# Splitting a head's turned probabilities with one operation on each engine instead of two

## The chip, the cores and the metric

The kernel runs on the 8 cores of one Trainium2 chip. Each core works on one tile of 128 query rows (batch 2 x 512 rows) and shares nothing with the others but the weights it reads. The metric is the device time of the slowest core in microseconds (us).

## The reference

Two transformer layers, float32, on x (2 x 512 x 1024) and a context (2 x 1024 x 1024). Layer norms stand ahead of each part.

```
x = x + fake_quant(layernorm(x)) @ fake_quant(context)
x = x + base_linear(layernorm(x)) + top-2-of-8 LoRA experts
q = rmsnorm(layernorm(x) @ Wq.T), 32 heads of 128
k, v = context @ Wk.T (rmsnorm), context @ Wv.T, 8 key/value heads
x = x + softmax(q @ k.T / sqrt(128) + mask) @ v @ Wo.T
x = x + gated low-rank experts (64 experts of rank 8, top 16)
```

The change lies in the attention: between the softmax of a head, 128 x 1024 probabilities in float32, and its product with the values.

## The kernel before

Every float32 matrix is split into a high half (float16 of the value) and a low half (float16 of what is left), and each product is three float16 passes on TensorE (high x high, high x low, low x high). ScalarE makes the high half, VectorE the low one. This holds for the weights, which stream in through a ring of five stages (`high(q)`, L456, and `low(q)`, L633, for the piece q), and for everything that TensorE has turned.

The order of work on each engine is written out by hand, and the engines meet at counting semaphores. The first part (to some 238 us) makes the values, keys and queries in "units" of 24 matmuls; the last three units are spread over heads 0 to 3 (`LATE_CHUNKS`), and VectorE and ScalarE work on them in heads 2 to 9 (`LATE_READ`, `LATE_TURNED`). Then follow 32 heads t, in 8 groups g of four (i is the place in the group). For each head the engines do, in this order:

- TensorE: the scores of head t + 3 (6 matmuls of 512 columns, L1105, after the mask of two heads earlier), the turn of head t (`turn`, 8 transposes of 128 x 128 float32 into banks 3 and 4, L1120), then 12 matmuls: half of the values' product of the group before (`weigh`, L1134, at i = 0 and 1) or one half of the output projection's share (`share`, L987, at i = 2 and 3). In head 30 and after head 31 the last group's value product is done in halves (`weigh_half`, L1147).
- ScalarE: the exponential of head t + 2 (L542), at i = 2 the high half of the group's values (`value_high`, L550), the division of head t + 1 (L555), the high half of head t's turned probabilities (L597, two operations of 4 blocks, one for each bank), the high halves of one or two weight pieces.
- VectorE: one reciprocal (L849), at i = 1 mostly a division (L854), at i = 2 the low half of the values (`value_low`, L859), at i = 3 and 0 the addition of a share (`share_add`, L866), the mask and row maximum of head t + 3 (`add_mask`, L841, 1024 columns over two banks), the low half of head t's turned probabilities (L904, two operations), the low halves of the weight pieces. Head 13 has the router's small split besides.

Three semaphores tie the turned probabilities together, each counted twice a head: `p_turned` (TensorE has filled a bank), `p_hi` (ScalarE has copied it), `p_lo` (VectorE has subtracted). The first four transposes of head t wait for the first `p_lo` of head t - 1, the last four for the second one. `weigh` waits for `p_lo` of its four heads, and the mask of head t for `p_turned` of head t - 4, whose place in the ring of probabilities it takes. SyncE issues the weight loads in order; the load of piece q waits for the low half of piece q - 5.

Of the kernel before, what the change touches and what calls it, by code (L numbers as in the profile page):

```python
# [9 lines left out]
ALU = mybir.AluOpType  # L10
ACT = mybir.ActivationFunctionType
# [3 lines left out]
P = 128  # L15
# [5 lines left out]
KT = KV // P  # L21
QT = S // P
NH, NG = 32, 8
HG = NH // NG
# [61 lines left out]
for g in range(NG):  # L86
    for c in range(PIECES):
        t = (3, 3, 4, 5)[c] if g == 0 else HG * g + c + max(3 - g, 0)
# [6 lines left out]
RING_E = 4  # L95
# [11 lines left out]
ONE_TURN = 18  # L107
# [37 lines left out]
def build(nc, x, ctx_kn, ctx_t, mask, quant, wblk, wra, lora_b, bias, normw, wqr, keys_t, out):  # L145
    with ExitStack() as mem:
        def sem(name):
            return mem.enter_context(nc.semaphore(name))

        def sb(name, shape, dt):  # L150
            return mem.enter_context(nc.sbuf_tensor(name, shape, dt))
# [27 lines left out]
        pt = [[c_mem[:, (2 * b + l) * BLK:(2 * b + l + 1) * BLK].rearrange("p (k n) -> p k n", k=KT)  # L179
               for l in range(2)] for b in range(2)]  # L180
# [4 lines left out]
        prob = [w_mem[:, 1, r // 2, :].bitcast(F32)[:, r % 2 * KV:(r % 2 + 1) * KV] for r in range(RING_E)]  # L185
# [10 lines left out]
        ident = sb("ident", [P, P], F32)  # L196
# [33 lines left out]
        psum = mem.enter_context(nc.psum_tensor("psum", [P, 8, W512], F32))  # L230
        bank = [psum[:, i, :] for i in range(8)]
# [2 lines left out]
        col_bank, prod_bank, low_bank = [bank[3], bank[4]], [bank[5], bank[6]], bank[7]  # L234
        c1_turned_bank = bank[5].bitcast(BF16).rearrange("p (k n) -> p k n", k=KT)

        turn_bank, share_bank = [bank[3], bank[4]], [bank[7], bank[2]]

        def value_bank(g, half=0):

# [36 lines left out]
        turned, t_hi, t_lo = sem("turned"), sem("t_hi"), sem("t_lo")  # L277
# [10 lines left out]
        p_turned, p_hi, p_lo = sem("p_turned"), sem("p_hi"), sem("p_lo")  # L288
# [79 lines left out]
        with nc.Block() as block:  # L368
# [81 lines left out]
            def _(act):  # L450
# [131 lines left out]
                for t in range(TILES):  # L582
                    g, i = t // HG, t % HG
                    if AHEAD <= t + 2 < TILES:
                        exp(t + 2)
                    if i == 2 and g >= 1:
                        value_high(g - 1)
                    if AHEAD <= t + 2 <= TILES and not DIVIDED_BY_DVE[t + 1]:
                        divide(t + 1)
                    if t == ROUTER_WITH:  # L590
                        act.wait_ge(router_in, 32)
                        nc.scalar.activation(wq_s[0][:, :], wq[:, :], ACT.Copy, scale=WSC).then_inc(wq_hi, 1)
                    if i == 0 and g >= 2:
                        act.wait_ge(o_done, g - 1)
                    for c in range(2):
                        act.wait_ge(p_turned, 2 * t + c + 1)
                        nc.scalar.activation(pt[g % 2][0][:, 4 * c:4 * c + 4, i * P:(i + 1) * P],  # L597
                                             turn_bank[c].rearrange("p (k n) -> p k n", k=4), ACT.Copy).then_inc(p_hi, 1)
                    if t == TILES - 1:
                        value_high(NG - 1, 0)  # L600
                    if t in LATE_READ:
                        unit(LATE_READ[t])
                    if t in LATE_TURNED:
                        turned_high(LATE_TURNED[t])
                    for q in SPLIT_WITH.get(t, ()):
                        high(q)
# [21 lines left out]
            def _(dve):  # L628
# [205 lines left out]
                def add_mask(t):  # L834

                    r = t % RING_E
                    if t >= RING_E:
                        dve.wait_ge(p_turned, 2 * (t - RING_E + 1))
                    dve.wait_ge(scored, t + 1)
                    dve.sem_inc(gate, 1)  # L840
                    nc.vector.tensor_tensor_reduce(  # L841
                        out=prob[r].rearrange("p (n w) -> p n w", n=2), in0=psum[:, score_bank(t):score_bank(t) + 2, :],
                        in1=maskt[:, :].rearrange("p (n w) -> p n w", n=2), scale=-1.0, scalar=BIG,
                        op0=ALU.add, op1=ALU.min, accum_out=stat[:, 0, r:r + 1]).then_inc(masked, 1)
# [38 lines left out]
                for t in range(TILES):  # L883
                    g, i = t // HG, t % HG
                    if AHEAD <= t + 2 < TILES:
                        invert(t + 2)
                        if DIVIDED_BY_DVE[t + 2]:
                            divide(t + 2)
                    if i == 2 and g >= 1:
                        value_low(g - 1)  # L890
                    if i == 0 and g >= 2:
                        share_add(g - 2, 1)
                    if i == 3 and g >= 1:
                        share_add(g - 1, 0)
                    if t + AHEAD < TILES:
                        add_mask(t + AHEAD)
                    if t == ROUTER_WITH:
                        dve.wait_ge(wq_hi, 1)
                        nc.vector.scalar_tensor_tensor(wq_s[1][:, :], wq[:, :], WSC, wq_s[0][:, :],
                                                       ALU.mult, ALU.subtract).then_inc(wq_lo, 1)  # L900
                    for c in range(2):
                        part = [p[:, 4 * c:4 * c + 4, i * P:(i + 1) * P] for p in pt[g % 2]]
                        dve.wait_ge(p_hi, 2 * t + c + 1)
                        nc.vector.tensor_tensor(part[1], turn_bank[c].rearrange("p (k n) -> p k n", k=4), part[0],  # L904
                                                ALU.subtract).then_inc(p_lo, 1)
                    if t == TILES - 1:
                        value_low(NG - 1, 0)
                    if t in LATE_READ:
                        unit(LATE_READ[t])
                    if t in LATE_TURNED:  # L910
                        turned_low(LATE_TURNED[t])
                    for q in SPLIT_WITH.get(t, ()):
                        low(q)
# [67 lines left out]
            def _(pe):  # L981
# [128 lines left out]
                def turn(t):  # L1110
                    by_dve = DIVIDED_BY_DVE[t]
                    pe.wait_ge(normed[by_dve], DIVIDED_BY_DVE[:t + 1].count(by_dve))
                    for c in range(2):
                        if t:
                            pe.wait_ge(p_lo, 2 * t + c - 1)
                        else:
                            pe.wait_ge(t_lo, ONE_TURN)
                        for j in range(4):
                            k = 4 * c + j
                            ins = nc.tensor.transpose(turn_bank[c][:, j * P:(j + 1) * P], prob[t % RING_E][:, k * P:(k + 1) * P],  # L1120
                                                      ident[:, :])
                        ins.then_inc(p_turned, 1)

                def weigh(g, quarter):

                    if quarter == 0:
                        if g:
                            pe.wait_ge(share_used, 2 * g)
                        else:
                            pe.wait_ge(unit_used, NU - 1)  # L1130
                        pe.wait_ge(p_lo, 2 * HG * (g + 1))
                    for k in (2 * quarter, 2 * quarter + 1):
                        for l, r in PASSES:
                            ins = nc.tensor.matmul(value_bank(g), v[l][:, g // HG, k, g % HG * P:(g % HG + 1) * P],  # L1134
                                                   pt[g % 2][r][:, k, :], start=(k == 0 and (l, r) == PASSES[0]),
                                                   stop=(k == KT - 1 and (l, r) == PASSES[-1]))
                    if quarter == 3:
                        ins.then_inc(o_done, 1)

                def weigh_half(half):  # L1140

                    g, cols = NG - 1, value_columns(NG - 1, half)
                    pe.wait_ge(masked, TILES - 1)
                    pe.wait_ge(p_lo, 2 * HG * g + HG * (half + 1))
                    for k in range(KT):
                        for l, r in PASSES:
                            ins = nc.tensor.matmul(value_bank(g, half)[:, cols], v[l][:, g // HG, k, g % HG * P:(g % HG + 1) * P],  # L1147
                                                   pt[g % 2][r][:, k, cols], start=(k == 0 and (l, r) == PASSES[0]),
                                                   stop=(k == KT - 1 and (l, r) == PASSES[-1]))
                    ins.then_inc(o_done, 1)  # L1150
# [31 lines left out]
                for t in range(TILES):  # L1182
                    g, i = t // HG, t % HG
# [48 lines left out]
                for c in range(2):  # L1232
                    pe.wait_ge(h_lo, 5 + c)
                    ins = rq_pass(0, 1, range(4 * c, 4 * c + 4))
# [88 lines left out]
```

## Time and profile before

| | before |
|---|---|
| median of 3 runs | 429.85 us (429.51 to 430.48) |
| profiled execution | 430.89 us |
| its span on the slowest core (core 4) | 429.1 us; the cores 426.1 to 429.1 |
| granted TensorE clock by core | 0.992 to 1.000 |
| busy share PE / PEld / DVE / ACT / POOL | 97 / 51 / 83 / 63 / 1% |
| HBM read | 61.45 MB, 144 GB/s over the span |

PE is TensorE's matmuls, PEld its weight loads, which run beside them, DVE is VectorE, ACT ScalarE, POOL GpSimd. The span is the time from the first to the last instruction of a core; the profiled execution's own time has a little around it. In a timeline, a row is a run of like instructions: its start in us from the beginning of the span, its length, the engine, the line, and in brackets how long the engine stood idle ahead of it and what released it. Matmuls are pipelined, so the length of a row of matmuls reaches into the next row.

### The profile page before, as it was taken

What the parts mean: (1) busy time and instruction counts of PE and PEld (TensorE: products, weight loads), DVE (VectorE), ACT (ScalarE), POOL (GpSimd) and SP (SyncE); (2) the same over time, 40 slices, a digit from 0 to 9 for tenths busy, and PEclk for the clock granted to TensorE, in tenths of its full rate; (3) what the DMA queues carried; (4) which work ended last, traced back from release to release, by engine and by line L of the source; (5) the groups of instructions that cost most, each with busy time, mean ns of one, the idle gap of its engine ahead of it and who ended that gap; (6) DMA issues with size and microseconds to landing.
All of it is one profiled execution on the core that took longest, in us unless ns stands there. A gap on an engine that the chain in (4) does not pass through costs nothing.

```text
span 429.1 us, 6116 instructions; the slowest of 8 cores (426.1 to 429.1 us)
## 1 busy us (share of the span) xinstructions
PE 417.4 (97%) x2186; PEld 217.9 (51%) x2187; DVE 355.3 (83%) x774; ACT 271.6 (63%) x531; POOL 3.4 (1%) x11
## 2 busy tenths in 40 slices
PE   6899999999999999999999999999999999999996
PEld 2344444454455445555445555554555555556564
DVE  2567998891599999799995989999999988997983
ACT  3536866242346654666636868889888888886720
POOL 1000000000000000000000000000000000000100
PEclk9699999999999999999999999999999999999999
DMA  7955999371726666477760341454454334434701
GB/s 160 343 183 125 317 247 274 99 197 70 171 76 176 200 172 175 124 164 196 183 183 7 98 99 37 117 141 127 120 152 135 107 99 113 130 100 124 218 5 49
DMA packets 18350, 62.36 MB, mean 145 GB/s; under 512 B 2320, under 2 KB 2704, under 8 KB 18320
## 3 DMA queue, kind: packets, MB, share of 16 engines
q1 hardware_dynamic: 18320, 61.98, 52.7%
q8 instruction: 17, 0.28, 0.3%
q14 instruction: 13, 0.11, 0.1%
HBM read 61.45 MB, written 0.52 MB: 144 GB/s over the span
## 4 chain that ended last, share of the span: by engine, by line
PE 88%; DVE 7%; DMA 2%; issue 1%; SPq 0%; ACT 0%; DVEq 0%
PE psum L1028 48%; PE psum L987 14%; PE psum L1105 9%; PE psum L1134 7%; PE psum L1120 6%; DMA v_mem<-in_ctx_t 2%; PE psum L1039 2%; PE psum L1147 1%; DVE w_mem L633 1%; DVE c_mem L904 1%; DVE w_mem L841 1%; PE psum L1059 1%; PE psum L1001 1%; DVE k_mem L633 1%; DVE xa L866 0%
## 5 line engine op out<-in xcount | busy, mean ns | idle before, releaser
L1028 PE MATMUL psum<-w_mem,c_mem 128*128 128x512 f16 x768 | 172.8, 384 | 3.7 <-DVE w_mem L814 3.0
L1028 PEld LDWEIGHTS psum<-w_mem,c_mem 128*128 128x128 f16 x768 | 75.4, 99 | 94.2 <-issue 4.0
L633 DVE SCALAR_TENSOR_TENSOR w_mem<-stage,w_mem 128x1024 f16<-128x1024 f32 x86 | 102.6, 1219 | 3.6 <-ACT w_mem L456 3.0
L456 ACT ACTIVATE w_mem<-stage 128x1024 f16<-128x1024 f32 x86 | 88.5, 1068 | 5.0 <-DMA stage<-in_wblk 4.9
L503 ACT ACTIVATE junk<-psum 128x128 bf16<-128x128 f32 x96 | 25.2, 280 | 51.4 <-PE psum L1028 51.4
L597 ACT ACTIVATE c_mem<-psum 128x512 f16<-128x512 f32 x64 | 34.7, 596 | 21.4 <-PE psum L1120 21.4
L1105 PE MATMUL psum<-k_mem,q_mem 128*128 128x512 f16 x192 | 46.7, 379 | 0.4 <-DVE stat L841 0.3
L841 DVE CUSTOM_DVE_ANT_0 w_mem<-psum,maskt 128x1024 f32<-128x1024 f32 x32 | 39.0, 1220 | 7.7 <-PE psum L1105 4.7
L987 PE MATMUL psum<-w_mem,h_mem 128*128 128x512 f16 x192 | 43.9, 379 | 1.5 <-DVE h_mem L859 0.7
L1028 PE MATMUL psum<-w_mem,ht 128*128 128x512 f16 x192 | 42.9, 379 | 0.0
L904 DVE TENSOR_TENSOR c_mem<-psum,c_mem 128x512 f16<-128x512 f32 x64 | 41.1, 683 | 1.0 <-ACT c_mem L597 0.9
L542 ACT ACTIVATE w_mem<-w_mem,stat 128x1024 f32<-128x1024 f32 x32 | 36.9, 1154 | 3.7 <-DVE stat L841 3.7
L1134 PE MATMUL psum<-c_mem,v_mem 128*128 128x512 f16 x168 | 38.5, 379 | 0.0
L494 ACT ACTIVATE v_mem<-psum 128x512 f16<-128x512 f32 x16 | 9.5, 592 | 38.5 <-PE psum L1028 38.5
L1120 PE MATMUL psum<-ident,w_mem 128*128 128x128 f32 x256 | 33.2, 273 | 0.0
L1120 PEld LDWEIGHTS psum<-ident,w_mem 128*128 128x128 f32 x256 | 29.9, 140 | 6.2
L1105 PEld LDWEIGHTS psum<-k_mem,q_mem 128*128 128x128 f16 x192 | 18.6, 98 | 21.7 <-DVE stat L841 0.6
L1028 PEld LDWEIGHTS psum<-w_mem,ht 128*128 128x128 f16 x192 | 18.8, 98 | 21.1
L987 PEld LDWEIGHTS psum<-w_mem,h_mem 128*128 128x128 f16 x192 | 18.6, 98 | 21.4 <-issue 2.4
L555 ACT ACTIVATE w_mem<-w_mem,stat 128x1024 f32<-128x1024 f32 x25 | 28.7, 1149 | 0.0
L704 DVE SCALAR_TENSOR_TENSOR v_mem<-psum,v_mem 128x512 f16<-128x512 f32 x16 | 11.0, 686 | 18.3 <-ACT v_mem L494 18.3
L1134 PEld LDWEIGHTS psum<-c_mem,v_mem 128*128 128x128 f16 x168 | 16.4, 98 | 16.7
(156 smaller groups left out, 384.2 us busy)
## 6 DMA issues: line engine op xcount, KB each, us to landing
stage<-in_wblk SPq DMA_DIRECT2D x94, 512.0 KB, 5.2
k_mem<-in_ctx_kn SPq DMA_DIRECT2D x8, 512.0 KB, 6.7
v_mem<-in_ctx_t SPq DMA_DIRECT2D x6, 512.0 KB, 8.5
v_mem<-in_ctx_t SPq DMA_DIRECT2D x4, 256.0 KB, 7.8
stage<-in_wblk SPq DMA_DIRECT2D x4, 256.0 KB, 8.7
stage<-in_wra SPq DMA_DIRECT2D x1, 544.0 KB, 7.0
xa<-in_x SPq DMA_DIRECT2D x1, 512.0 KB, 9.9
stage<-in_lora_b SPq DMA_DIRECT2D x1, 512.0 KB, 6.0
```

Of the source, the lines that this page charges most:

```text
L456: nc.scalar.activation(parts(q, 0), staged(q), ACT.Copy, scale=WSC).then_inc(w_hi, 1)
L542: nc.scalar.activation(prob[r], prob[r], ACT.Exp, bias=stat[:, 0, r:r + 1], scale=-1.0, accum_out=stat[:, 1, r:r + 1]).then_inc(exped, 1)
L555: nc.scalar.activation(prob[r], prob[r], ACT.Copy, scale=stat[:, 2, r:r + 1]).then_inc(normed[0], 1)
L597: nc.scalar.activation(pt[g % 2][0][:, 4 * c:4 * c + 4, i * P:(i + 1) * P], turn_bank[c].rearrange("p (k n) -> p k n", k=4), ACT.Copy).the ...
L633: nc.vector.scalar_tensor_tensor(parts(q, 1), staged(q), WSC, parts(q, 0), ALU.mult, ALU.subtract)\
L841: nc.vector.tensor_tensor_reduce(out=prob[r].rearrange("p (n w) -> p n w", n=2), in0=psum[:, score_bank(t):score_bank(t) + 2, :], in1=mask ...
L904: nc.vector.tensor_tensor(part[1], turn_bank[c].rearrange("p (k n) -> p k n", k=4), part[0], ALU.subtract).then_inc(p_lo, 1)
L987: ins = nc.tensor.matmul(dst, left[k][l], right[k][r], start=(first and k == 0 and (l, r) == PASSES[0]), stop=(last and k == n - 1 and (l, ...
L1028: ins = nc.tensor.matmul(bank[u % UNIT_BANKS], left, w[r][:, k, :], start=(k == 0 and (l, r) == PASSES[0]), stop=(k == KC - 1 and (l, r) = ...
L1105: ins = nc.tensor.matmul(bank[score_bank(t) + n], qt[l][:, t, :], kt[r][:, g, n * W512:(n + 1) * W512], start=((l, r) == PASSES[0]), stop= ...
L1120: ins = nc.tensor.transpose(turn_bank[c][:, j * P:(j + 1) * P], prob[t % RING_E][:, k * P:(k + 1) * P], ident[:, :])
L1134: ins = nc.tensor.matmul(value_bank(g), v[l][:, g // HG, k, g % HG * P:(g % HG + 1) * P], pt[g % 2][r][:, k, :], start=(k == 0 and (l, r) ...
```

## The change

A head's turned probabilities are split by one ScalarE operation over both banks (128 x 1024) and one VectorE operation, and `p_turned`, `p_hi` and `p_lo` are counted once a head. The eight transposes wait once, for the whole split of the head before, and signal once, after the eighth. The counts that others wait for are halved accordingly. Nothing else is moved.

```diff
-        turn_bank, share_bank = [bank[3], bank[4]], [bank[7], bank[2]]
+        share_bank = [bank[7], bank[2]]
+        turn_banks = psum[:, 3:5, :].rearrange("p b (k n) -> p (b k) n", k=4)
...
-                    for c in range(2):
-                        act.wait_ge(p_turned, 2 * t + c + 1)
-                        nc.scalar.activation(pt[g % 2][0][:, 4 * c:4 * c + 4, i * P:(i + 1) * P],
-                                             turn_bank[c].rearrange("p (k n) -> p k n", k=4), ACT.Copy).then_inc(p_hi, 1)
+                    act.wait_ge(p_turned, t + 1)
+                    nc.scalar.activation(pt[g % 2][0][:, :, i * P:(i + 1) * P], turn_banks, ACT.Copy).then_inc(p_hi, 1)
...
-                        dve.wait_ge(p_turned, 2 * (t - RING_E + 1))
+                        dve.wait_ge(p_turned, t - RING_E + 1)
...
-                    for c in range(2):
-                        part = [p[:, 4 * c:4 * c + 4, i * P:(i + 1) * P] for p in pt[g % 2]]
-                        dve.wait_ge(p_hi, 2 * t + c + 1)
-                        nc.vector.tensor_tensor(part[1], turn_bank[c].rearrange("p (k n) -> p k n", k=4), part[0],
-                                                ALU.subtract).then_inc(p_lo, 1)
+                    part = [p[:, :, i * P:(i + 1) * P] for p in pt[g % 2]]
+                    dve.wait_ge(p_hi, t + 1)
+                    nc.vector.tensor_tensor(part[1], turn_banks, part[0], ALU.subtract).then_inc(p_lo, 1)
...
-                    for c in range(2):
-                        if t:
-                            pe.wait_ge(p_lo, 2 * t + c - 1)
-                        else:
-                            pe.wait_ge(t_lo, ONE_TURN)
-                        for j in range(4):
-                            k = 4 * c + j
-                            ins = nc.tensor.transpose(turn_bank[c][:, j * P:(j + 1) * P], prob[t % RING_E][:, k * P:(k + 1) * P],
-                                                      ident[:, :])
-                        ins.then_inc(p_turned, 1)
+                    if t:
+                        pe.wait_ge(p_lo, t)
+                    else:
+                        pe.wait_ge(t_lo, ONE_TURN)
+                    for k in range(KT):
+                        ins = nc.tensor.transpose(turn_banks[:, k, :], prob[t % RING_E][:, k * P:(k + 1) * P], ident[:, :])
+                    ins.then_inc(p_turned, 1)
...
-                        pe.wait_ge(p_lo, 2 * HG * (g + 1))
+                        pe.wait_ge(p_lo, HG * (g + 1))
...
-                    pe.wait_ge(p_lo, 2 * HG * g + HG * (half + 1))
+                    pe.wait_ge(p_lo, HG * g + HG // 2 * (half + 1))
```

## Rows read from the trace of the kernel before

**Rows 1.** The page, busy us of each engine (share of the span) and instructions.

```profile
PE 417.4 (97%) x2186; PEld 217.9 (51%) x2187; DVE 355.3 (83%) x774; ACT 271.6 (63%) x531; POOL 3.4 (1%) x11
```

**Rows 2.** Waits of TensorE, 238 to 410 us: total, times, longest us.

```profile
PE psum L987 <- DVE h_mem L859: 0.7, 1, 0.7
PE psum L987 <- issue: 0.6, 1, 0.6
PE psum L1105 <- DVE stat L841: 0.3, 1, 0.3
```

**Rows 3.** Busy time by stretch: PE, PEld, DVE, ACT, POOL; PEclk, DMA share, GB/s.

```profile
336.00:355.00 19.00, 19.00 (x106) 10.62 (x105) 17.31 (x29) 16.18 (x25) 0.00 (x0) 1.00 0.38 112
```

**Rows 4.** Timeline of head 15: start, us, engine, line, operation.

```profile
320.78 1.04 PE L1120 MATMUL psum<-ident,w_mem 128*128 128x128 f32 x8
...
321.12 1.23 DVE L841 CUSTOM_DVE_ANT_0 w_mem<-psum,maskt 128x1024 f32<-128x1024 f32 x1 [0.19 <-issue]
...
321.42 1.08 ACT L597 ACTIVATE c_mem<-psum 128x512 f16<-128x512 f32 x2 [0.87 <-PE psum L1120]
...
321.65 2.75 PE L987 MATMUL psum<-w_mem,h_mem 128*128 128x512 f16 x12
...
322.27 1.28 DVE L904 TENSOR_TENSOR c_mem<-psum,c_mem 128x512 f16<-128x512 f32 x2
...
322.38 1.06 ACT L456 ACTIVATE w_mem<-stage 128x1024 f16<-128x1024 f32 x1
...
323.48 1.23 DVE L633 SCALAR_TENSOR_TENSOR w_mem<-stage,w_mem 128x1024 f16<-128x1024 f32 x1
...
325.54 1.04 PE L1120 MATMUL psum<-ident,w_mem 128*128 128x128 f32 x8
```

**Rows 5.** Groups by line and form on ScalarE: count, busy us, mean ns.

```profile
L542 ACT ACTIVATE w_mem<-w_mem,stat 128x1024 f32<-128x1024 f32 x32 | 36.9, 1154 | 3.7 <-DVE stat L841 3.7
...
L597 ACT ACTIVATE c_mem<-psum 128x512 f16<-128x512 f32 x64 | 34.7, 596 | 21.4 <-PE psum L1120 21.4
...
L526 ACT ACTIVATE k_mem<-psum 128x1024 bf16<-128x1024 bf16 x1 | 1.0, 1015 | 0.0
```

**Rows 6.** Timeline at heads 17 and 18.

```profile
334.61 0.69 DVE L859 TENSOR_TENSOR h_mem<-psum,h_mem 128x512 f16<-128x512 f32 x1 [0.31 <-ACT h_mem L550]
...
335.93 2.75 PE L987 MATMUL psum<-w_mem,h_mem 128*128 128x512 f16 x12
```

**Rows 7.** Timeline, heads 3 to 6.

```profile
259.03 1.09 ACT L597 ACTIVATE c_mem<-psum 128x512 f16<-128x512 f32 x2 [1.78 <-PE psum L1120]
...
259.88 1.28 DVE L904 TENSOR_TENSOR c_mem<-psum,c_mem 128x512 f16<-128x512 f32 x2
...
274.49 1.47 PE L1105 MATMUL psum<-k_mem,q_mem 128*128 128x512 f16 x6 [0.34 <-DVE stat L841]
```

**Rows 8.** Timeline, heads 8 to 14.

```profile
286.87 1.08 ACT L597 ACTIVATE c_mem<-psum 128x512 f16<-128x512 f32 x2 [0.63 <-PE psum L1120]
...
287.66 1.28 DVE L904 TENSOR_TENSOR c_mem<-psum,c_mem 128x512 f16<-128x512 f32 x2
...
294.58 0.98 PEld L1105 LDWEIGHTS psum<-k_mem,q_mem 128*128 128x128 f16 x6 [0.53 <-DVE q_mem L696]
...
316.87 2.29 PEld L987 LDWEIGHTS psum<-w_mem,h_mem 128*128 128x128 f16 x12 [0.35 <-issue]
```

**Rows 9.** Timeline, heads 29 to 31 and the last share.

```profile
387.42 1.07 ACT L597 ACTIVATE c_mem<-psum 128x512 f16<-128x512 f32 x2
...
389.56 1.04 PE L1120 MATMUL psum<-ident,w_mem 128*128 128x128 f32 x8
...
396.28 1.08 ACT L597 ACTIVATE c_mem<-psum 128x512 f16<-128x512 f32 x2 [3.06 <-PE psum L1120]
...
396.91 1.29 DVE L904 TENSOR_TENSOR c_mem<-psum,c_mem 128x512 f16<-128x512 f32 x2 [0.37 <-ACT c_mem L597]
...
404.25 2.33 PEld L987 LDWEIGHTS psum<-w_mem,h_mem 128*128 128x128 f16 x12 [0.26 <-issue]
```

## The prediction

> **What bounds the kernel now.** I read the page's shares first, then the waits on each engine, the busy time by stretch, and last the timeline head by head. TensorE is busy 97% of the span, VectorE 83%, ScalarE 63% [rows 1]. Between 238 and 410 us, which holds the 32 attention heads, TensorE waits only three times with its releaser named, 1.6 us together, and each time behind VectorE's work or with no releaser seen [rows 2]. In a plain stretch of four heads (336 to 355 us) TensorE is busy 19.00 of 19.00 us and VectorE 17.31 [rows 3]: TensorE sets the pace, VectorE has 1.69 / 4 = 0.42 us to spare a head. So a saving on ScalarE or VectorE is worth nothing in such a stretch, and a delay costs nothing until it passes the slack. What decides is the few places where VectorE's chain already reaches TensorE.
>
> One plain head shows the order of things [rows 4]. Call T the start of its turn on TensorE (320.78). The eight transposes take 0.87 us (to 321.65), so four take 0.43. ScalarE starts its first copy at T + 0.64, which is 0.21 after the fourth transpose. VectorE does the mask from T + 0.34 and reaches the split at T + 1.49, when ScalarE's first half is already there (T + 0.64 + 0.60). The next turn is at T + 4.76.
>
> **What the change costs, part by part.** First the durations. A ScalarE copy takes 596 ns [rows 5] and the pair 1.08; it holds the engine 0.96 us (321.42 to 322.38). The VectorE pair lasts 1.28 us and holds the engine 1.21 us (322.27 to 323.48), while one operation of 1024 columns over two banks, the mask, holds it 1.15 us (321.12 to 322.27) [rows 4]. I take one split of 1024 to save VectorE 0.07 us and to last 1.21 us; bounds 1.15 and 1.28, the mask's hold and the pair's length. For ScalarE no row shows a 1024-column f32 copy out of two banks. The nearest is the 1024-column bf16 copy out of one bank, 1015 ns [rows 5]: I take 1.02 us. Lower bound 0.96 (the hold of the pair), upper bound 1.15 from the exponential of 1024 columns, 1154 ns [rows 5]. ScalarE so saves about 0.05 us a head.
>
> Now the chain of a head. The one signal comes after the eighth transpose: + 0.43 us, ScalarE starts at T + 1.07. VectorE may begin only when the whole copy is there: T + 1.07 + 1.02 + 0.04 = T + 2.13, against T + 1.49 when it is on time. The 0.04 is the step from ScalarE to VectorE (396.28 + 0.60 to 396.91 [rows 9]). So VectorE is to stand idle up to 0.64 us a head, in a head whose slack is 0.42, to save 0.07. The split ends at T + 3.34 instead of T + 2.77 (322.27 + 1.28).
>
> What does a plain head then lose? After the split come one weight split (1.14 us), an inversion and a share or value step (0.75 us together): the next mask starts at T + 2.13 + 1.14 + 1.14 + 0.75 = T + 5.16 to 5.25 instead of T + 5.10, and ends before T + 6.4, still ahead of the next split at T + 6.89. Nothing piles up. The next turn needs the split at T + 4.76 and gets it at T + 3.41. Queued behind the waiting split on VectorE are this weight split (the loads on SyncE wait for it) and the mask, for which the scores wait two heads later; both have over 1 us. So a plain head costs nothing. The closest point in each group is the value step: it starts at 334.61, and the share's matmuls that need it start at 335.93 [rows 6]. ScalarE's part of it comes 0.4 later, which puts the end at 335.0 + 0.68 + 0.07 = 335.75. That is 0.2 us to spare before the matmuls; I price it at 0, with 0.2 a group for the four groups 4 to 7 as the upper bound, 0.8 us.
>
> Three places early in the heads are not plain.
> 1. Head 3 to the first share. ScalarE starts on head 3 at 259.03, so T is 258.39. VectorE reaches the split at 259.88 and must now wait until T + 2.13 = 260.52: + 0.64. From there VectorE works through without a pause (late projection units, weight splits) to the mask whose end releases the scores at 274.49 [rows 7]. Two merged splits on the way give back 0.14, so TensorE starts 0.50 later, and the first share, after a third merged split, 0.43 to 0.50 later. Term: **+0.45**.
> 2. Head 8 to the scores of head 13. ScalarE starts at 286.87 and VectorE at 287.66 [rows 8]. After the change ScalarE ends at 286.87 + 0.43 + 1.02 = 288.32 and VectorE starts at 288.36, + 0.70. A key split, a weight split, a division and a mask follow, with no pause; two merged splits give back 0.14. The scores waited already at 294.58 for VectorE's query split [rows 8]; TensorE was free only 0.2 before. So 0.55 of it is lost anew: **+0.55**.
> 3. Head 12 with two weight splits and head 13 with VectorE's own division and the router's split in the way: the value step came just too late (0.35 idle before the weights at 316.87 [rows 8]). VectorE waits 0.64 at head 12, and has some 0.4 of slack in these two heads: **+0.25**.
>
> The end of the heads. Here there are no more scores between the turns, and ScalarE is nearly full. Its copy of head 29 began at 387.42 because ScalarE was not free before; shifted 0.43 less 0.05 by head 28 it begins at 387.80, ends 388.82, and VectorE's split ends 388.86 + 1.21 = 390.07. The turn of head 30 starts at 389.56 now [rows 9] and then at 390.14: + 0.57. The turn of head 31 is as much later. Its copy: 396.28 + 0.57 + 0.43 = 397.28, its split starts at 398.34 instead of 396.91, + 1.43, or + 1.36 behind the shorter split. From here VectorE's chain (value step, weight splits, share) runs nearly without a pause to the value step that releases the last share's second half at 404.25 [rows 9]; about 0.2 was lost there to ScalarE and is regained. Term: **+1.15**. After that everything follows TensorE and moves as a whole.
>
> Sum: 0.45 + 0.55 + 0.25 + 1.15 = 2.4 us. The profiled execution took 430.89 us (span 429.1 and 1.8 around it), so 433.3; the median of the runs is 1.04 lower, so **432.3 us**, 0.56% slower.
>
> The Trainium skill (Perfetto Trace Analysis, Optimizing Scalar/DVE Operations) says both things: larger operations help a saturated engine, and where ScalarE or VectorE aren't saturated but cause bubbles elsewhere, breaking instructions up lets work finish sooner. By the second rule the change is wrong here; the stretch with 0.42 us of VectorE slack a head agrees with its condition. The same section gives a fixed cost of about 125 ns for a VectorE access to PSUM, which would make the saving 32 x 0.125 = 4 us of VectorE time (an estimate from that page); the rows show 0.07 a head, and the sum goes by them.
>
> **The rivals.**
> - Faster: VectorE is the real limiter of the whole stage and each merged operation is worth its saving. 32 x 0.07 = 2.2 us less, 427.6; with the saving felt only at the heads in the chains above, about ten, 0.7 us, 429.2. It decides if VectorE reaches its split later than T + 2.13 in most heads, so that ScalarE's whole copy is hidden. Heads 4 and 5 are so, being behind VectorE's late units; head 3, head 8 and the plain ones are not. The rule on saturated engines, of the same section of the skill, would say this. Chance 0.07.
> - No change (within 0.9 us): the delays are absorbed. It needs my places 1 and 2 to have slack that the timeline doesn't show and the tail to be covered by the transfers or by ScalarE. For it: TensorE is never seen to wait for a split of the probabilities. Against it: 274.49, 294.58 and 404.25 are three starts that VectorE already releases late. 429.9. Chance 0.12.
> - Slower by more: the plain heads lose too. ScalarE at 1.15 and VectorE at 1.28 add 0.2 at each of the five waits, 1.0, and the value step of four groups 0.8: 432.3 + 1.8 = 434.1. Chance 0.21.
> - My forecast, 431.3 to 433.2: 0.60.
>
> **How the numbers follow.** What a measurement can tell from no change is 0.2%, 0.86 us. Slower by over that: 0.60 + 0.21 = 0.81; same 0.12; faster 0.07. The range runs from the upper edge of no change, 430.3, to the slower rival, 434.1; left out are faster, most of same, and what lies beyond 434.1, 2 in 10.
>
> **What the profile after would show.** Right: one ScalarE row of about 1.02 us starting at T + 1.07; VectorE waiting for it about 0.6 us in most heads, some 12 to 18 us in all; plain heads still 4.76 us; TensorE pauses of about 0.8, 0.7 (scores of head 13) and longer ones before the shares; a pause of 0.5 before the turn of head 30; the start of the last share's second half 2.4 later than now. Wrong: VectorE's wait for the copy near zero, or plain heads over 4.8 us, or ScalarE's single copy as long as two, 1.2 us, which would add 0.2 a chain. The prediction fails most easily where I took VectorE's chain to have no pause between 260 and 273 us.

## The result and the profile after

The changed kernel takes 433.37 us in the median of 4 runs (432.34 to 434.02), the kernel before 429.75 (429.51 to 430.48): ratio 1.0075, 95% interval 1.0057 to 1.0093, that is 2.4 to 4.0 us slower. Here and below, medians' ratios and their intervals compare only executions in which no half of the chip ran at a clearly lower granted clock than the other. The profiled execution took 433.24 us, its slowest core (7) 431.3.

The page first: busy time of the engines, then VectorE's split before and after and ScalarE's copy after (busy us, mean ns, idle before and its releaser).

```profile
PE 417.9 (97%) x2187; PEld 217.7 (50%) x2187; DVE 352.8 (82%) x742; ACT 269.4 (62%) x499; POOL 3.4 (1%) x11
...
L904 DVE TENSOR_TENSOR c_mem<-psum,c_mem 128x512 f16<-128x512 f32 x64 | 41.1, 683 | 1.0 <-ACT c_mem L597 0.9
...
L902 DVE TENSOR_TENSOR c_mem<-psum,c_mem 128x1024 f16<-128x1024 f32 x32 | 39.1, 1223 | 12.9 <-ACT c_mem L597 12.9
L597 ACT ACTIVATE c_mem<-psum 128x1024 f16<-128x1024 f32 x32 | 32.7, 1023 | 26.2 <-PE psum L1115 26.2
```

VectorE has 32 instructions fewer and is busy 2.5 us less than in [rows 1], ScalarE 2.2 us less. The work became cheaper, as the change says. But VectorE now stands idle 12.9 us ahead of its split, where it was 1.0 us (the row of L904 is of the kernel before). A part of this is idle time that has moved: ahead of the mask it falls from 7.7 us to 2.0. The waits of TensorE and of VectorE from 238 to 412 us (total, times, longest us):

```profile
PE psum L984 <- issue: 1.4, 3, 0.6
PE psum L1102 <- DVE stat L840: 0.8, 1, 0.8
PE psum L984 <- DVE h_mem L858: 0.6, 1, 0.6
PE psum L1102 <- DVE q_mem L695: 0.6, 1, 0.6
PE psum L1115 <- DVE c_mem L902: 0.4, 1, 0.4
...
DVE c_mem L902 <- ACT c_mem L597: 12.9, 23, 1.2
```

Against [rows 2] TensorE waits 3.8 us instead of 1.6: more for the mask (0.8 for 0.3), for the query split made in head 9 (0.6; before, only the weight load's row showed a pause there, 0.53 in [rows 8]), newly for a split of the probabilities (0.4, before the turn of head 30), and more ahead of the shares. The plain stretch answers [rows 3]:

```profile
337.00:356.00 19.00, 19.00 (x106) 10.64 (x105) 16.95 (x25) 15.96 (x21) 0.00 (x0) 1.00 0.39 111
```

Still 19.00 of 19.00 us for TensorE, with VectorE busy 0.36 us less, which is worth nothing. Now the timeline at the places where it goes wrong (answering [rows 7, 8, 9], with head 15, [rows 4], between them).

```profile
258.05 1.04 PE L1115 MATMUL psum<-ident,w_mem 128*128 128x128 f32 x8
...
259.12 1.02 ACT L597 ACTIVATE c_mem<-psum 128x1024 f16<-128x1024 f32 x1 [1.83 <-PE psum L1115]
...
260.18 1.23 DVE L902 TENSOR_TENSOR c_mem<-psum,c_mem 128x1024 f16<-128x1024 f32 x1 [0.56 <-ACT c_mem L597]
...
274.56 1.47 PE L1102 MATMUL psum<-k_mem,q_mem 128*128 128x512 f16 x6 [0.76 <-DVE stat L840]
...
295.17 0.98 PEld L1102 LDWEIGHTS psum<-k_mem,q_mem 128*128 128x128 f16 x6 [1.10 <-DVE q_mem L695]
...
317.67 2.29 PEld L984 LDWEIGHTS psum<-w_mem,h_mem 128*128 128x128 f16 x12 [0.57 <-issue]
...
321.58 1.04 PE L1115 MATMUL psum<-ident,w_mem 128*128 128x128 f32 x8
...
326.34 1.04 PE L1115 MATMUL psum<-ident,w_mem 128*128 128x128 f32 x8
...
389.66 1.23 DVE L902 TENSOR_TENSOR c_mem<-psum,c_mem 128x1024 f16<-128x1024 f32 x1 [0.80 <-ACT c_mem L597]
...
391.03 1.06 PE L1115 MATMUL psum<-ident,w_mem 128*128 128x128 f32 x8 [0.37 <-DVE c_mem L902]
...
399.27 1.22 DVE L902 TENSOR_TENSOR c_mem<-psum,c_mem 128x1024 f16<-128x1024 f32 x1 [1.24 <-ACT c_mem L597]
...
406.36 2.29 PEld L984 LDWEIGHTS psum<-w_mem,h_mem 128*128 128x128 f16 x12 [0.85 <-issue]
```

Head 3: the copy starts at T + 1.07, the split at T + 2.13, both as forecast; VectorE had reached it 0.56 us earlier. Heads 15 to 16: 321.58 to 326.34, 4.76 us, unchanged. At the end VectorE waits 1.24 us for the copy of head 31 and the last share's second half follows it: 148.31 us after the turn of head 3, where it was 145.86.

The two profiles are of cores whose heads begin at slightly different times, so from here on everything is counted from the turn of head 3 (258.39 before, 258.05 after) to the second half of the last statistics (408.08 and 410.15). These starts agree within 0.03 us on all eight cores of either kernel. This interval is **149.69 us before and 152.10 after, + 2.41**.

| us after the turn of head 3 | before | after | later by |
|---|---|---|---|
| turn of head 6 | 17.41 | 17.82 | 0.41 |
| turn of head 10 | 37.50 | 38.43 | 0.93 |
| turn of head 15 | 62.39 | 63.53 | 1.14 |
| turn of head 28 | 124.25 | 125.39 | 1.14 |
| turn of head 29 | 127.71 | 128.95 | 1.24 |
| turn of head 30 | 131.17 | 132.98 | 1.81 |
| second statistics | 149.69 | 152.10 | 2.41 |

### The profile page after: what moved, and what is told of

It is laid out like the page before. It is cut to its first block, busy times and chain, and to the rows that moved or that the text cites. A ratio compares the mean times of both kernels' runs of the same rounds, so it can differ in the third digit from the quotient of the medians.

```text
span 431.3 us, 6053 instructions; the slowest of 8 cores (429.2 to 431.3 us)
## 1 busy us (share of the span) xinstructions
PE 417.9 (97%) x2187; PEld 217.7 (50%) x2187; DVE 352.8 (82%) x742; ACT 269.4 (62%) x499; POOL 3.4 (1%) x11
## 4 chain that ended last, share of the span: by engine, by line
PE 85%; DVE 8%; DMA 2%; issue 2%; ACT 2%; SPq 0%; DVEq 0%; ACTq 0%
PE psum L1025 48%; PE psum L984 14%; PE psum L1102 8%; PE psum L1115 6%; PE psum L1128 5%; PE psum L1036 2%; DMA v_mem<-in_ctx_t 2%; DVE c_mem L902 2%; PE psum L1141 1%; DVE w_mem L632 1%; DVE w_mem L840 1%; PE psum L1056 1%; ACT c_mem L597 1%; PE psum L998 1%; DVE k_mem L632 1%
## 5 line engine op out<-in xcount | busy, mean ns | idle before, releaser
L902 DVE TENSOR_TENSOR c_mem<-psum,c_mem 128x1024 f16<-128x1024 f32 x32 | 39.1, 1223 | 12.9 <-ACT c_mem L597 12.9
L597 ACT ACTIVATE c_mem<-psum 128x1024 f16<-128x1024 f32 x32 | 32.7, 1023 | 26.2 <-PE psum L1115 26.2
```

Of the source, the lines that this page charges most:

```text
L597: nc.scalar.activation(pt[g % 2][0][:, :, i * P:(i + 1) * P], turn_banks, ACT.Copy).then_inc(p_hi, 1)
L902: nc.vector.tensor_tensor(part[1], turn_banks, part[0], ALU.subtract).then_inc(p_lo, 1)
```

## The experiments

All but the first are built from the kernel before, with four lists of heads (their line numbers are other ones). `()` is the kernel before, all 32 heads in all four lists the changed one.

```diff
+def counted(ones, t, c=1):
+    return sum(1 if n in ones else 2 for n in range(t)) + (1 if t in ones else c + 1)
...
+                    if t in ONE_COPY:
+                        act.wait_ge(p_turned, counted(ONE_SIGNAL, t))
+                        nc.scalar.activation(pt[g % 2][0][:, :, i * P:(i + 1) * P], turn_banks, ACT.Copy).then_inc(p_hi, 1)
+                    for c in range(0 if t in ONE_COPY else 2):
...
+                    if t in ONE_LOW:
+                        dve.wait_ge(p_hi, counted(ONE_COPY, t))
+                        nc.vector.tensor_tensor(part[1], turn_banks, part[0], ALU.subtract).then_inc(p_lo, 1)
+                    for c in range(0 if t in ONE_LOW else 2):
...
+                        if t and not (c and t in ONE_WAIT):
+                            pe.wait_ge(p_lo, counted(ONE_LOW, t - 1, 1 if t in ONE_WAIT else c))
...
+                        if c or t not in ONE_SIGNAL:
+                            ins.then_inc(p_turned, 1)
```

In the profiles of seven of the eleven runs the granted TensorE clock was below 1 already ahead of the heads (mean over the span 0.98 to 0.99 on the cores read here), which makes comparisons of whole times wide. Where it was back at 1.00 in the heads, the interval from head 3 to the statistics did not feel this. It is the measure below, read on core 0 unless another core is named. In three profiles (of head 3 alone, heads 8 and 9 alone, and ScalarE's one copy) cores 0 to 3 ran at a granted clock of 0.88 to 0.89 in the mean and stayed below 1 in the heads (0.94 from 294 to 400 us on core 0 in the run of ScalarE's one copy), and their intervals are 159 to 162 us; there core 4 is read, and cores 4 to 7 agree within 0.02 us. Each interval is from one profiled execution.

**The change once more** (the file unchanged).

> The changed kernel itself, run once more. If the cost is the 2.4 us that the chain of starts gives from the turn of head 3 on (2.58 us in the two profiles), the ratio should come out near 1.006 (2.4 / 430). The rival: something beyond that chain, since the first comparison of medians gave 3.6 us (1.0075, interval 1.0057 to 1.0093); then it stays near 1.008 and the cores' spans differ by more than 2.6 us.

Measured: 1.0047, interval 0.9973 to 1.0121, too wide to tell 2.4 from 3.6 us. The interval counted from head 3: 152.1 on all eight cores, the same as in the first profile. The chain explains 2.4 us; whether the other 1.2 us of the first medians are more than the scatter of four runs is left open. Two things speak for scatter and don't prove it. In the first profile before, the turn of head 3 comes at 255.5 to 258.4 us from core to core, a spread of 2.9 us against the 1.2 to be explained, and the slowest core gives the time. And the run of nine heads below, whose chain is 2.5 us longer, has a ratio of 1.0062, 2.7 us.

**One wait and one signal on TensorE, four operations.**

```diff
+ONE_COPY, ONE_LOW = (), ()
+ONE_SIGNAL = ONE_WAIT = tuple(range(TILES))
```

> Only TensorE's side of the change: one wait and one signal a head, but two copies on ScalarE and two subtractions on VectorE. My theory (what counts is how late VectorE's first subtraction may start, at the places where its chain sets TensorE): ScalarE at T + 1.07, VectorE at T + 1.07 + 0.60 + 0.04 = T + 1.71 instead of T + 1.49, so 0.2 at place 1, 0.2 at place 2, 0.1 at place 3, and at the end 0.3 for the turn of head 30 and 0.4 for the split of head 31: 1.2 us slower, half of the whole change. Rival A (the merged operations themselves cost, for instance by reading two banks): no change here. Rival B (the one wait and signal on TensorE is all of it): 2.4 us or more.

Measured: 151.76, + 2.1 us, where I expected 1.2 and rival B 2.4 or more: nearer to the rival's number than to mine. A miss, and the timeline of head 3 says why (T = 260.55):

```profile
261.62 1.08 ACT L611 ACTIVATE c_mem<-psum 128x512 f16<-128x512 f32 x2 [1.78 <-PE psum L1140]
...
262.25 1.29 DVE L922 TENSOR_TENSOR c_mem<-psum,c_mem 128x512 f16<-128x512 f32 x2
...
263.77 0.17 DVE L724 TENSOR_SCALAR ss<-ss 128x4 f32<-128x4 f32 x1 [0.23 <-ACT junk L514]
```

VectorE starts its split at T + 1.70, 0.21 late, as expected. But its next instruction needs the squares that ScalarE makes right after its copies, and ScalarE is 0.43 late as a whole: 0.23 more. I had followed the delay on VectorE alone. The turn of head 6 is 0.44 later, no less than in the changed kernel (0.41). Up to the turn of head 28 the late signal alone costs 1.3 us, more than the whole change (1.14), and after it 0.8 of the whole change's 1.3. Once the signal is late, the two merged operations together give a little back up to head 28 and cost only at the end.

**One wait alone.**

```diff
+ONE_COPY, ONE_LOW, ONE_SIGNAL = (), (), ()
+ONE_WAIT = tuple(range(TILES))
```

> The kernel before, but the first transpose of a head waits for both subtractions of the head before; signals, copies and subtractions stay in halves. My theory: the second subtraction ends 1.9 us before the next turn in plain heads and 0.5 or more before it at the end (head 28), so no change, at most 0.1 us. Rival B (the wait is what costs) says 1 us or more.

Measured: the turn of head 31 is at 137.27 (137.25 to 137.27 on the eight cores; before 137.23 to 137.25). No change up to there. Behind it this edit has no more work, and the statistics scatter: the first ones at 148.26 to 148.55, the second at 149.7 to 150.1, with a granted clock of 0.95 on core 0 from 396 to 412 us (before 1.00). So of the one wait and one signal it is the signal that costs.

**VectorE's one operation alone.** It brings the one wait with it, which the run before showed to cost nothing.

```diff
+ONE_COPY, ONE_SIGNAL = (), ()
+ONE_LOW = ONE_WAIT = tuple(range(TILES))
```

> Signals and ScalarE's copies in halves as before, VectorE's subtraction in one operation. My theory: VectorE may start at T + 0.64 + 1.08 + 0.04 = T + 1.76, 0.27 later than before, and saves 0.07 a head: place 1 costs 0.1, place 2 0.15, place 3 0.1, the end 0.2 for the turn of head 30 and 0.4 for head 31: about 1.0 us slower. Rival C (VectorE's time is what limits and each merged operation is worth its saving): 0.7 to 2.2 us faster, since here ScalarE isn't held back.

Measured: 150.55, + 0.86 us; the ratio 1.0017 (0.9990 to 1.0045) agrees but can't tell it from nothing. Rival C is refuted: VectorE's operation is cheaper and the kernel is later. Two thirds of it (0.56) arise after the turn of head 28. VectorE waits in head 29 for the second copy, and TensorE for the split ahead of the turn of head 30:

```profile
389.09 1.22 DVE L918 TENSOR_TENSOR c_mem<-psum,c_mem 128x1024 f16<-128x1024 f32 x1 [0.86 <-ACT c_mem L611]
...
390.46 1.06 PE L1140 MATMUL psum<-ident,w_mem 128*128 128x128 f32 x8 [0.17 <-DVE c_mem L918]
```

**ScalarE's one copy, VectorE's two subtractions.**

```diff
+ONE_LOW = ()
+ONE_COPY = ONE_SIGNAL = ONE_WAIT = tuple(range(TILES))
```

> TensorE's one wait and signal and ScalarE's one copy a head, but VectorE's subtraction in two operations. My theory: VectorE still starts only when the whole copy is there, and does not get the 0.07 us a head back that the changed kernel gets where VectorE works without a pause. From the turn of head 3 to the second statistics 152.1 in the changed kernel; here 0.07 more at some six splits of the chains that TensorE waits for: 152.5. The rival (the later signal alone is the cost, ScalarE's single copy costs nothing): 151.8, as with one signal and four operations.

Measured (core 4): 152.67, + 3.0 us; 0.17 over my number, 0.9 over the rival's. With the late signal given, the single copy costs 0.9 us, and the single subtraction behind it gives 0.57 back (I had expected 0.4, 0.07 at six splits). Waiting for a whole copy is dear, and once it is waited for, two operations are the wrong choice.

**The plain heads alone.**

```diff
+ONE_COPY = ONE_LOW = ONE_SIGNAL = ONE_WAIT = tuple(range(15, 28))
```

> The whole change, but in heads 15 to 27 alone (13 of 32 heads); the others stay in halves. From the turn of head 3 to the end of the statistics' second half the kernel before takes 149.7 us on every core (start of the second row), the changed one 152.1. My theory (a stall in a plain head costs nothing, because the split is needed only 1.3 us after it ends): 149.7, no change, though VectorE waits 0.6 us in each of these heads, some 7 us together. Rival (each stall costs a part, 2.42 us over 32 heads is 0.076 a head): 150.7.

Measured: 149.69, ratio 0.999 (0.9973 to 1.0007). Nothing, while VectorE waits in every one of the 13 heads (core 3, 300 to 390 us):

```profile
DVE c_mem L918 <- ACT c_mem L608: 6.2, 13, 0.6
```

**The nine dear heads alone.**

```diff
+ONE_COPY = ONE_LOW = ONE_SIGNAL = ONE_WAIT = (3, 8, 9, 12, 13, 28, 29, 30, 31)
```

> The whole change in heads 3, 8, 9, 12, 13 and 28 to 31 alone (9 of 32). My theory: these carry all of it, and without the merged operations of heads 4 and 5, which gave 0.14 back, it is a little dearer: 152.2 us where the changed kernel has 152.1. Rival (cost by the number of heads): 149.7 + 9 x 0.076 = 150.4.

Measured: 152.22, + 2.53 us, ratio 1.0062 (1.0038 to 1.0086). Nine heads carry the whole cost and 0.12 more, which the other 23 give back.

**The last four heads alone.**

```diff
+ONE_COPY = ONE_LOW = ONE_SIGNAL = ONE_WAIT = (28, 29, 30, 31)
```

> The whole change in heads 28 to 31 alone. My theory: the changed kernel loses 1.29 of its 2.42 us after the turn of head 28, so 149.7 + 1.3 = 151.0. If that part were a late effect of the delay made earlier (transfers or ScalarE displaced by heads 3 to 27), it would be well under 1 us: below 150.5.

Measured: 150.97, + 1.28; the changed kernel loses 1.27 after the turn of head 28. The end stands by itself.

**Head 3 alone, and heads 8 and 9 alone.**

```diff
+ONE_COPY = ONE_LOW = ONE_SIGNAL = ONE_WAIT = (3,)
...
+ONE_COPY = ONE_LOW = ONE_SIGNAL = ONE_WAIT = (8, 9)
```

> The whole change in head 3 alone. With the nine dear heads changed, the turn of head 6 came 0.46 later. My theory: one head's stall at the start of VectorE's chain is passed on whole and nothing later takes it back: 149.7 + 0.46 = 150.15. If the kernel has slack behind it that absorbs it (the rival of no change): 149.7 to 149.8.

> The whole change in heads 8 and 9 alone. With the nine dear heads changed, the turn of head 10 lost 1.05 - 0.46 = 0.59 between the turns of heads 6 and 10. My theory: the places add up, so 149.7 + 0.6 = 150.3, all of it before the scores of head 13. If the loss there needs the delay of place 1 ahead of it: 149.7 to 149.9.

Measured (core 4): head 3 alone delays the turns of heads 6 and 10 by 0.47, but the turn of head 15 and the end by 0.20. Heads 8 and 9 alone delay head 10 by 0.58, head 15 and the end by 0.30. Both miss: 0.27 is taken back on the way. The pause ahead of the share in head 14 [rows 8] is where. It is 0.31 us on TensorE before (316.90, less the turn's start at 315.72 and 0.87 for the transposes). With head 3 alone it is 0.04:

```profile
317.39 1.04 PE L1140 MATMUL psum<-ident,w_mem 128*128 128x128 f32 x8
318.30 2.75 PE L1005 MATMUL psum<-w_mem,h_mem 128*128 128x512 f16 x12
```

(318.30 less 317.39 and 0.87.) VectorE's value step ahead of it starts 0.13 after the turn of head 14 (317.52) in place of 0.40 (316.12 to 315.72 before): counted from head 3, that turn has become 0.47 later and the value step only 0.20, so the pause takes 0.27 of the delay up, once. With heads 8 and 9 alone the pause is 0.04 as well. In the changed kernel it is there again and longer, 0.53 (317.70 less 316.30 and 0.87). I put that down to heads 12 and 13, which are changed too; no run changes these two alone.

**One VectorE operation only where VectorE comes late.**

```diff
+ONE_COPY, ONE_SIGNAL, ONE_WAIT = (), (), ()
+ONE_LOW = (0, 1, 4, 5, 6, 10, 13, 14)
```

> A version between the two: signals and ScalarE's copies in halves everywhere, VectorE's subtraction in one operation only in heads 0, 1, 4, 5, 6, 10, 13 and 14, where VectorE came to it after both copies were there. My theory: each such head gives VectorE 0.07 back and delays nothing; three of them stand in chains that TensorE waits for at place 1, so 149.7 - 0.2 = 149.5, a gain too small for the comparison of times (0.05%). Rival C (merged operations as such are bad, or worth much more): above 149.9, or below 149.0.

Measured: 149.54 (149.52 to 149.54 on the eight cores, before 149.66 to 149.69), 0.15 us earlier than before; the ratio 0.9994 (0.9978 to 1.0010) can't show it. The scores that waited 0.34 us for the mask in [rows 7] now wait 0.28:

```profile
272.56 1.47 PE L1123 MATMUL psum<-k_mem,q_mem 128*128 128x512 f16 x6 [0.28 <-DVE stat L855]
```

That is all that the cheaper operation is worth in these eight heads: 0.15 us where it delays nothing. It is not a measured gain in the kernel's time.

## Why the prediction held, and where it didn't

Direction, sum and the main line of the mechanism held: 2.4 us forecast on the chain, 2.41 measured from head 3 to the statistics, and 2.35 between the two profiled executions (430.89 to 433.24). The medians lie 3.6 us apart (interval 2.4 to 4.0), the forecast of 432.3 was 1.1 below 433.37. That is within the range, but 0.2 above the narrower band that I had called my forecast, 431.3 to 433.2, and by its number alone closer to the dearer rival's 434.1; what tells them apart is the plain heads, which cost nothing. No run settled the remainder. The range's lower end was also worked out wrongly: the upper edge of no change is 429.85 + 0.86 = 430.7, not 430.3. By steps:

- Durations: ScalarE's copy 1.02 us forecast, 1023 ns measured; VectorE's split 1.21 and 1223 ns, holding the engine 1.14. Its saving of 0.07 a head, 2.2 us in all, against 2.0 measured in its own rows (41.1 to 39.1) and 2.5 on the whole engine. By the Trainium skill's fixed cost of about 125 ns for a VectorE access to PSUM (Perfetto Trace Analysis, Optimizing Scalar/DVE Operations) it would have been 4 us, an estimate from that page. The trace shows less, 2.0 to 2.5, and the measurement decides.
- The chain of a head, T + 1.07 and T + 2.13: exact at head 3. VectorE's wait, 12 to 18 us forecast: 12.9, in 23 of the 32 heads; 0.56 at head 3, where I had 0.64.
- Plain heads at nothing, with up to 0.8 us for the four value steps as a bound: shown by changing only them, 149.69. The rival that every stall costs a part falls with it.
- Place 1, + 0.45: 0.41 at head 6. Place 2, + 0.55: 0.52 by head 10. Place 3, + 0.25: 0.21 by head 15. The end, + 1.15: 1.27. These are differences of up to 0.12 in both directions that cancel in the sum. My working left out the turn of head 29, which lost 0.10, and had 0.57 for that of head 30 from 28 on, measured 0.67. TensorE's pauses: 0.76 before the scores at 274.56 (forecast 0.8), 0.61 before the scores of head 13 (0.7), 0.37 before the turn of head 30 (0.5).
- What failed is in the working, not in the sum. I treated the places as independent and as a matter of VectorE. Changed alone, head 3 is worth 0.20 and heads 8 and 9 are worth 0.30, because the pause in head 14 takes back 0.27; in the full change that pause is there again, so place 3 stands for more than its 0.21. And I put the price on VectorE's wait for the whole copy (0.64): the run with one signal is 2.1 us slower without any merged operation, by way of ScalarE, which is 0.43 late for everything after its copies. The parts don't simply add up: 2.1 for the signal, 0.9 more for the single copy, 0.57 less for the single subtraction. That the sum came out to 0.01 us is therefore in part luck.
- The rivals: faster fell (VectorE's one operation alone: + 0.86). No change fell. The Trainium skill's second rule (Perfetto Trace Analysis, Optimizing Scalar/DVE Operations) says that breaking up operations of an engine that isn't saturated but causes bubbles on others may let work finish sooner. The runs agree: two signals and four operations 149.69, one signal and four operations 151.76, one and two 152.10; in the heads where TensorE has no pause, breaking up is worth nothing (149.69 either way).

## What to carry to other kernels

Before two short operations behind a producer are joined, compare what the join saves (here 0.07 us a head) with how much later the first of them may start (0.43 us for the signal, then 0.42 for the whole copy, 1.02 instead of 0.60), and do it at each place where the engine's chain reaches the bottleneck, not as a sum over all instances. Follow the delay also on the engine in the middle: all that it does after the copy comes late too. Small pauses of the bottleneck absorb one delay, not two, so the cost of a part alone and its share in the whole can differ.

## What the runs showed of the chip

ScalarE reads 1024 columns across two PSUM banks at the pace of two copies of 512: 1023 ns against 596 each (1.08 us as a pair), and VectorE's subtraction over both banks takes 1223 ns, as long as the mask's 1219. With both forms the starts from head 3 to the statistics are reproduced within 0.03 us from core to core as long as the granted clock is 1.00 from head 3 on, even when it was lower ahead of it (0.91 from 0 to 100 us on core 5 of the run with one signal). This is why a difference of 0.15 us can be read there and not in the kernel's time. Where the clock was lower within the heads, it can't: 159 to 162 us on cores 0 to 3 of three of the profiles.
